# Query projections in array tiles ahead of attention, first rotations without VectorE

### What does this kernel compute?

```python
q_lat = rmsnorm(hidden_states @ q_a_w, q_a_norm_w)                       # 1024 x 192
q = (q_lat @ q_b_w).reshape(b, s, H, QKD).transpose(0, 2, 1, 3)          # H = 32, QKD = 128 + 64
q_nope, q_pe = (q[..., :NOPE], q[..., NOPE:])
ckv = hidden_states @ kv_a_w
kv_lat, k_pe = (ckv[..., :KV_RANK], ckv[..., KV_RANK:])                  # KV_RANK = 64
kv = (rmsnorm(kv_lat, kv_a_norm_w) @ kv_b_w).reshape(b, s, H, NOPE + VD).transpose(0, 2, 1, 3)
q_pe = rope_interleaved(q_pe, pos)
k_pe = rope_interleaved(k_pe[:, None, :, :], pos)
scores = (jnp.einsum('bhqd,bhkd->bhqk', q_nope, k_nope) + jnp.einsum('bhqd,bhkd->bhqk', q_pe, k_pe)) * QKD ** (-0.5)
idx_scores = ...                      # an index with 16 heads of 128
_, topk_idx = jax.lax.top_k(idx_scores, TOPK)                            # TOPK = 128 of 1024 keys
scores = jnp.where(mask[:, None], scores, -jnp.inf)
attn = jax.nn.softmax(scores, axis=-1)
out = jnp.einsum('bhqk,bhkd->bqhd', attn, v).reshape(b, s, H * VD)
return out @ o_w
...
x = x + s * _silu(_L0_ffn_ref(...))
```

### Which lines change?

The projections of all four blocks now stand ahead of attention. In each, the rope and the latent projection of a block are interleaved, and the second contraction (64 rows) uses array tiles: rows 64 to 127 for rope, rows 0 to 63 for latent; the weight products `Wc` are made in two column tiles of 64. The raw rope part of blocks 0 and 1 is copied out of PSUM by ScalarE, its swapped copy is made by two transfers issued by ScalarE, and GpSimd does both multiplications of the rotation; VectorE no longer breaks its top-k for them. The projections of block 3 are parked in SBUF by two ScalarE copies, the gate's exponential stands ahead of these, and blocks 2 and 3 are still rotated by VectorE in attention. Ten of the 32 normalizations (`norm`) go to ScalarE. PSUM banks and the three lists are laid out anew.

```diff
+        parked = [hreg[:, :, :].rearrange("p a n -> p (a n)")[:, k:k + BP * P] for k in (0, 3 * VOW)]
...
-        CB, PB = (6, 6, 7, 7), (7, 1, 7, 7)
-        VOB = [7] + [(7, 0, 1)[p % 3] for p in range(NPAIR - 1)]
-        FFNB = 0
+        CB, PB = (6, 0, 3, 4), (7, 1, 7, 5)
+        VOB = [7] + [(2, 6, 0)[p % 3] for p in range(NPAIR - 1)]
+        FFNB = 6
...
-            G.memset(qT[Q2:P, 1, :], 0.0).then_inc(s_zero, 1)
+            G.memset(Wc[Q2:P, :, 1, :], 0.0).then_inc(s_zero, 1)
             pool.wait_ge(s_zero, 1)
-            G.memset(Wc[Q2:P, :, 1, :], 0.0).then_inc(s_zero, 1)
-            pool.wait_ge(s_zero, 2)
 
...
-                m2v = m2[:, :].rearrange("p (h n) -> p h n", h=BP)
-                pool.wait_ge(s_rot, 2 * b + 2)
+                m1v, m2v = (m[:, :].rearrange("p (h n) -> p h n", h=BP) for m in (m1, m2))
+                if b < 2:
+                    pool.wait_ge(s_swap, 32 * (b + 1))
+                    link(G.tensor_tensor(m1v, m1v, ropeC[:, :].unsqueeze(1).broadcast_to([P, BP, P]), ALU.mult))
+                else:
+                    pool.wait_ge(s_rot, 2 * (b - 2) + 2)
                 link(G.tensor_tensor(m2v, m2v, ropeS[:, :].unsqueeze(1).broadcast_to([P, BP, P]), ALU.mult))
                 G.tensor_tensor(m1[:, :], m1[:, :], m2[:, :], ALU.add).then_inc(s_rope, 1)
                 pool.wait_ge(s_rope, b + 1)
 
             def queries(b):
-                rotate(b)
-                low_queries(b, 0, cf, s_ch, s_cl)
+                if b:
+                    rotate(b)
+                low_queries(b, 0, cf if b < 3 else parked[1], s_ch, s_cl)
                 low_queries(b, 1, m1, s_ph, s_pl)
 
 
@@ -456,6 +460,8 @@
             G.tensor_tensor(ro[:, :, :, 0], ro[:, :, :, 0], kt4[:, :, :, 0], ALU.subtract)
...
+            pool.wait_ge(s_ksq, NT)
+            G.tensor_scalar(small[:, 216:224], small[:, 208:216], 1.0 / KVR, EPS, ALU.mult, ALU.add).then_inc(s_kms, 1)
...
+            rotate(0)
...
+            def raw_rope_queries(b):
+
+                act.wait_ge(s_pe, b + 1)
+                if b:
+                    act.wait_ge(s_pl, 2 * b)
+                else:
+                    act.wait_ge(s_krope, 1)
+                copy(m1[:, :], ps[:, PB[b], :]).then_inc(s_raw, 1)
+                act.wait_ge(s_raw, b + 1)
+                for a in range(2):
+                    nc.scalar.dma_start(m2[a:P:2, :], m1[1 - a:P:2, :]).then_inc(s_swap, 16)
+
+            def park_queries(b):
+
+                act.wait_ge(s_pe, b + 1)
+                copy(parked[0], ps[:, PB[b], :]).then_inc(s_park, 1)
+                act.wait_ge(s_c, b + 1)
...
             products(1)
             act.wait_ge(s_kms, 1)
             nc.scalar.activation(small[:, 224:232], small[:, 216:224], ACT.Sqrt).then_inc(s_krt, 1)
+            raw_rope_queries(0)
             latent_queries(0)
             high_latent_queries(0)
 
@@ -634,24 +665,28 @@
             copy(Vhl[:, :, 0, :], kbuf[:, :, 0:KVR]).then_inc(s_vh, 1)
             products(2)
             products(3)
-            rope_queries(0)
             act.wait_ge(s_wkcol, 64)
             vo_products(0, VOB[0])
+            rope_queries(0)
             whole_and_high_keys(0)
             whole_and_high_keys(1)
-            latent_queries(1)
-            high_latent_queries(1)
             whole_and_high_keys(2)
             act.wait_ge(s_ffn, 1)
             copy(zbuf, ps[:, FFNB, :]).then_inc(s_zc, 1)
+            vo_products(1, VOB[1])
+            latent_queries(1)
             whole_and_high_keys(3)
-            for p in range(1, ROPE_AFTER):
+            vo_products(2, VOB[2])
+            raw_rope_queries(1)
+            high_latent_queries(1)
+            for p in range(3, ROPE_AFTER):
                 vo_products(p, VOB[p])
             rope_queries(1)
+            act.wait_ge(s_z, 1)
+            nc.scalar.activation(ebuf, zbuf, ACT.Exp, scale=-1.0).then_inc(s_e, 1)
+            park_queries(3)
             for p in range(ROPE_AFTER, EARLY_PAIRS):
                 vo_products(p, VOB[p])
-            act.wait_ge(s_z, 1)
-            nc.scalar.activation(ebuf, zbuf, ACT.Exp, scale=-1.0).then_inc(s_e, 1)
 
...
+                elif w[0] == "norm":
+                    i = w[1]
+                    act.wait_ge(s_av, LAST_CHUNK[i] + 1)
+                    act.wait_ge(s_rden, i + 1)
+                    if i >= NQ:
+                        act.wait_ge(s_ott, i // NQ)
+                    nc.scalar.activation(On[:, block_of(i), :], ps[:, OBANK, 0:KVR], ACT.Copy, scale=rden[:, i:i + 1]).then_inc(s_on, 1)
...
-                pe = ps[:, PB[b], :]
-                dve.wait_ge(s_pe, b + 1)
-                if b:
-                    dve.wait_ge(s_pl, 2 * b)
+                if b < 3:
+                    pe = ps[:, PB[b], :]
+                    dve.wait_ge(s_pe, b + 1)
                 else:
-                    dve.wait_ge(s_krope, 1)
+                    pe = parked[0]
+                    dve.wait_ge(s_park, 1)
+                dve.wait_ge(s_pl, 2 * b)
                 V.stream_shuffle(m2[:, :], pe, SWAP).then_inc(s_rot, 1)
                 V.tensor_tensor(m1[:, :].rearrange("p (h n) -> p h n", h=BP), pe.rearrange("p (h n) -> p h n", h=BP),
                                 ropeC[:, :].unsqueeze(1).broadcast_to([P, BP, P]), ALU.mult).then_inc(s_rot, 1)
@@ -873,15 +916,9 @@
                 V.max(top8[:, :], acc[:, :]).then_inc(s_top, 1)
                 dve.wait_ge(s_top, 2 * k + 1)
                 V.match_replace(acc[:, :], top8[:, :], acc[:, :], TAKEN).then_inc(s_top, 1)
-                if k == 3:
-
-                    dve.wait_ge(s_ksq, NT)
-                    V.tensor_scalar(small[:, 216:224], small[:, 208:216], 1.0 / KVR, EPS, ALU.mult, ALU.add).then_inc(s_kms, 1)
                 if k == 4:
                     dve.wait_ge(s_krt, 1)
                     V.reciprocal(small[:, 232:240], small[:, 224:232]).then_inc(s_krec, 1)
-                if k in (5, 9):
-                    rotate((k - 5) // 4)
                 dve.wait_ge(s_top, 2 * k + 2)
...
                 for h in range(BH):
-                    mm(ps[:, WCB[b % 2][0], h * KVR:(h + 1) * KVR], w[:, h, 0:P], w[:, h, QR:QR + KVR])
+                    for a in range(2):
+                        half = slice(a * KVR, (a + 1) * KVR)
+                        mm(ps[half, WCB[b % 2][0], h * KVR:(h + 1) * KVR], w[:, h, half], w[:, h, QR:QR + KVR])
                 for k in range(BH // 2):
                     for a, h in enumerate((k, k + BH // 2)):
                         last = mm(ps[a * Q2:(a + 1) * Q2, WCB[b % 2][1], k * KVR:(k + 1) * KVR], w[:, h, P:QR], w[:, h, QR:QR + KVR])
                 last.then_inc(s_wc, 1)
-
-            def project(bank, w):
-
-                for p in range(BP):
-                    cols = slice(p * P, (p + 1) * P)
-                    mm(ps[:, bank, cols], w[:, 0, cols], qT[:, 0, :], True, False)
-                    last = mm(ps[:, bank, cols], w[:, 1, cols], qT[:, 1, :], False, True)
-                return last
-
-            def rope_queries(b):
-                pe.wait_ge(s_pairw[b % 2], 16 * (b // 2 + 1))
-                if b == 1:
-                    pe.wait_ge(s_ckvc, 2)
-                elif b == 2:
-                    pe.wait_ge(s_voc, EARLY_PAIRS)
-                elif b == 3:
-                    pe.wait_ge(s_cf, 3)
-                project(PB[b], pairw[:, b % 2]).then_inc(s_pe, 1)
-
-            def latent_queries(b):
-                pe.wait_ge(s_wcc, 3 * (b + 1))
-                if b == 1:
-                    pe.wait_ge(s_cf, 1)
-                elif b:
-                    pe.wait_ge(s_rot, 2 * b + 2)
-                project(CB[b], Wc[:, b % 2]).then_inc(s_c, 1)
 
...
+            def both_queries(b):
+
+                w, wc = pairw[:, b % 2], Wc[:, b % 2]
+                pe.wait_ge(s_pairw[b % 2], 16 * (b // 2 + 1))
+                pe.wait_ge(s_wcc, 3 * (b + 1))
+                if b == 1:
+                    pe.wait_ge(s_ckvc, 2)
+                elif b == 2:
+                    pe.wait_ge(s_voc, 1)
+                    pe.wait_ge(s_ktf, 2)
+                elif b == 3:
+                    pe.wait_ge(s_ktf, 4)
+                for p in range(BP):
+                    cols = slice(p * P, (p + 1) * P)
+                    mm(ps[:, PB[b], cols], w[:, 0, cols], qT[:, 0, :], p == 0, False)
+                    mm(ps[:, CB[b], cols], wc[:, 0, cols], qT[:, 0, :], p == 0, False)
+                for p in range(BP):
+                    cols = slice(p * P, (p + 1) * P)
+                    rope = mm(ps[:, PB[b], cols], w[Q2:P, 1, cols], qT[Q2:P, 1, :], False, p == BP - 1)
+                    latent = mm(ps[:, CB[b], cols], wc[0:Q2, 1, cols], qT[0:Q2, 1, :], False, p == BP - 1)
+                rope.then_inc(s_pe, 1)
+                latent.then_inc(s_c, 1)
 
             products(0)
             products(1)
-            pe.wait_ge(s_zero, 2)
-            rope_queries(0)
-            latent_queries(0)
-            rope_queries(1)
```

(143 more changed lines are left out.)

### What did one profiled run look like?

How to read it: one execution, slowest core, us unless ns; L and a number is a source line. 1 busy time by engine, 2 the same in 40 slices (tenths; PEclk the granted TensorE clock), 3 DMA queues, 4 the chain that set the end, 5 groups by cost and what they waited for, 6 DMA issues and landing times.

```text
span 189.9 us, 4195 instructions; the slowest of 8 cores (189.0 to 189.9 us)
## 1 busy us (share of the span) xinstructions
PE 179.4 (94%) x1499; PEld 143.5 (76%) x1499; DVE 153.0 (81%) x372; ACT 128.2 (67%) x281; POOL 49.3 (26%) x54
## 2 busy tenths in 40 slices
PE   6967999999999999989897999999999999999993
PEld 6844759998889999963232889898888888689662
DVE  2688676339999999999999639978898999989753
ACT  2145824238886477789989898899896885578510
POOL 8000000000000261499896537534600000000000
PEclk9999999999999999999999999999999999999999
DMA  6999989989981059979360130000000000000001
GB/s 134 301 307 331 320 295 404 336 275 338 350 290 65 0 185 294 289 231 295 123 209 40 36 121 0 5 0 0 3 2 3 0 3 0 2 3 2 3 0 55
DMA packets 7668, 26.83 MB, mean 141 GB/s; under 512 B 1248, under 2 KB 2528, under 8 KB 6496
## 3 DMA queue, kind: packets, MB, share of 16 engines
q1 hardware_dynamic: 7648, 26.56, 42.5%
HBM read 26.17 MB, written 0.39 MB: 140 GB/s over the span
## 4 chain that ended last, share of the span: by engine, by line
PE 80%; ACT 9%; DVE 4%; DMA 4%; issue 2%; SPq 0%; ACTq 0%
PE ps L962 68%; PE ps L1214 9%; DMA xreg<-in_x 4%; ACT Qh L496 2%; ACT ireg L620 1%; PE ps L987 1%; ACT treg L496 1%; ACT treg L615 1%; PE ps L1234 1%; DVE small L731 1%; DVE Sm L905 1%; ACT Wc L496 1%; DVE pairw L946 0%; ACT xreg L510 0%; DVE m L868 0%
## 5 line engine op out<-in xcount | busy, mean ns | idle before, releaser
L496 ACT ACTIVATE treg<-ps 128x384 f16<-128x384 f32 (+4 forms) x56 | 26.8, 501 | 9.8 <-PE ps L1214 6.3
L905 DVE CUSTOM_DVE_ANT_0 Sm<-ps,xreg 128x128 f32<-128x128 f32 (+7 forms) x32 | 24.0, 751 | 6.3 <-PE ps L962 4.5
L661 ACT ACTIVATE treg<-Sm,nmax 128x128 f32<-128x128 f32 (+7 forms) x32 | 24.7, 772 | 4.0 <-PE ps L1214 3.4
L928 DVE TENSOR_TENSOR treg<-ps,treg 128x384 f16<-128x384 f32 (+3 forms) x48 | 25.8, 545 | 1.3 <-ACT treg L496 1.2
L1214 PE MATMUL ps<-ident,treg 128*128 128x128 f32 x144 | 22.5, 277 | 0.2 <-ACT treg L661 0.2
L962 PEld LDWEIGHTS ps<-Vhl,treg 128*128 128x128 f16 x432 | 17.3, 98 | 5.5 <-issue 4.4
L962 PE MATMUL ps<-Vhl,treg 128*128 128x64 f16 x432 | 19.7, 193 | 0.5 <-DVE On L913 0.5
L873 DVE MAX8 top<-acc 128x8 f32<-128x1024 f32 x16 | 19.6, 1227 | 0.5
L875 DVE MATCH_REPLACE8 acc<-top,acc 128x1024 f32<-128x1024 f32 x16 | 19.3, 1209 | 0.0
L962 PE MATMUL ps<-KTh,Qh 128*128 128x512 f32 (+3 forms) x48 | 19.1, 397 | 0.0
L962 PE MATMUL ps<-KTl,Qh 128*128 128x512 f32 (+3 forms) x48 | 17.7, 368 | 0.0
(11 more groups left out here) (178 smaller groups left out, 366.8 us busy)
## 6 DMA issues: line engine op xcount, KB each, us to landing
ireg<-in_iqw SPq DMA_DIRECT2D x4, 1024.0 KB, 19.2
hreg<-in_headw SPq DMA_DIRECT2D x4, 1024.0 KB, 10.1
ireg<-in_vow SPq DMA_DIRECT2D x5, 576.0 KB, 12.0
spare<-in_vow SPq DMA_DIRECT2D x5, 576.0 KB, 15.7
xreg<-in_x SPq DMA_DIRECT2D x4, 512.0 KB, 9.3
pairw<-in_pairw SPq DMA_DIRECT2D x4, 512.0 KB, 11.4
hreg<-in_vow SPq DMA_DIRECT2D x3, 576.0 KB, 8.2
xreg<-in_WbT SPq DMA_DIRECT2D x1, 1024.0 KB, 13.3
```

Source lines behind the costliest of these rows:

```text
L496: return nc.scalar.activation(out, in_, ACT.Copy)
L661: nc.scalar.activation(Pr[i % 2][:, 0:n], Sm2[i % 2][:, 0:n], ACT.Exp, bias=nmax[:, i:i + 1], scale=-1.0, accum_out=den[:, i:i + 1]).then_ ...
L905: V.tensor_tensor_reduce(Sm2[i % 2][:, 0:n], src, mrep[:, mask_at(b):mask_at(b) + n], -SCALE, 3.0e38, ALU.add, ALU.min, nmax[:, i:i + 1]). ...
L928: V.tensor_tensor(PTl[:, n % NBUF, 0:nb * P], ps[:, BANK["turn", n], 0:nb * P], PTh[:, n % NBUF, 0:nb * P], ALU.subtract).then_inc(s_lo, 1)
```

### How fast was the old version?

| | before |
|---|---|
| median of 3 runs, us | 192.04 (191.70 to 192.32) |
| the profiled execution, us | 191.74 |
| its span on the slowest core, us | 189.9 |
| busy PE / DVE / ACT / POOL, us | 179.4 / 153.0 / 128.2 / 49.3 |
| granted TensorE clock | 0.998 to 1.0 on all cores |
| chain that ended last | PE 80%, ACT 9%, DVE 4%, DMA 4% |
| issue to landing, 576 KB `vow` transfer into `ireg`, median us | 12.0 |

### Did it help?

The kernel now needs 1.8% more time.

The changed kernel takes 195.64 us (median of 6 runs, 194.65 to 197.29) against 192.03 us before: ratio 1.018, 95% interval 1.0147 to 1.0214, so it is 3.5 us slower. The profiled execution took 195.90 us, with a span of 194.1 us on its slowest core, core 7. The spans of the eight cores lie between 190.1 and 194.1 us; before, between 189.0 and 189.9 us. In some executions of the kernels in this document part of the cores ran at a mean clock of 0.85 to 0.90 and the time was 203 to 217 us; all times and ratios here are from the other executions.

A forecast was written before the change was run, and what follows sets the result against it. The prediction took TensorE to set the pace in attention, with TensorE, ScalarE and GpSimd nearly continuously busy before the scores. Its terms, -8 + 4 + 1.5 = -2.5 us on 192.03, gave 189.5 us, range 186.8 to 192.3.

The forecast's parts named there:

- the wait for the swap: Ahead of attention, before GpSimd's rotation of blocks 0 and 1: the sum had no term for the swapping transfers' flight.
- GpSimd's two extra multiplications: Ahead of attention: about 1.3 us each, moving GpSimd's end from 102.8 to 105.4 us, inside the 108 us start of attention.
- strongest way to a slower kernel: Swapping transfers queue behind weight traffic; GpSimd, then ScalarE, start scores some 6 us late, about 195 us; slower had chance 0.14.
- Start of attention: TensorE's projections ahead of attention: plus 5 us net, less 1 for narrower weight products, so 104.2 + 4 = 108.2 us.
- the single microsecond allowed for: Ahead of attention on TensorE: narrower weight products were to save 1 us.
- Attention itself: Four projection blocks leave attention, about 8 us of TensorE less; about 1.5 us comes back as idle start-up waits.
- TensorE sets the pace: In attention TensorE was taken as the limit, busy 20.00 of 20.00 us, against VectorE 17.64 and ScalarE 16.71.
- The shorter top-k: VectorE's top-k ahead of attention becomes 2.5 us shorter, with no gain counted since the mask isn't what comes last.
- the ten normalizations on ScalarE: Moved from VectorE: ease VectorE but add to ScalarE; counted as nothing.

### Why was the prediction wrong?

**The main cause of the slower kernel is the swapping transfer.** The change took 3.5 us more than the kernel before (ratio 1.018). The changed kernel with only the four transfers left out, all its other operations kept, took 0.9947 times the time before; with VectorE rotating blocks 0 and 1 again, inside the top-k, it took 0.9877 times, 189.3 us in the profiled execution. The transfers thus cost about 4.5 us (1.018 - 0.9947 = 0.0233 of 192 us), and the new way to rotate as a whole about 5.8 us (1.018 - 0.9877 = 0.0303, with an uncertainty of some 1.7 us).

**How two transfers of 128 KB come to cost that much.** This is the step of the prediction that failed, the wait for the swap, which it put at nothing. It set GpSimd's two extra multiplications of 1.3 us against its slack and had it done at 105.4 us; no term stood for the flight of the transfers. GpSimd's last low part ended at 110.0 us on the slowest core, 47.2 us after the first MAX8 (forecast 105.4 - 60.8 = 44.6), and with the transfers left out it ended at 41.2, though the two extra multiplications stayed in. The first pair took 6.4 to 9.6 us from issue to landing on the eight cores, where the DMA engines were 0.95 to 1.03 busy (75 to 80 us); the second pair took 2.0 to 2.1 us, on core 7 at 96 us with the engines 0.32 busy. The two pairs are alike in size, shape and queue. No run took the weight traffic away, so that the traffic makes the difference is read from them and not tried. The Trainium skill's page DMA: Bandwidth & Descriptors, section Issuing engines are not separate DMA queues, says that transfers started by any engine run on the same 16 DMA engines and interleave; by it, issuing from ScalarE's queue gives no way past the weights, and the trace agrees, at up to 9.6 us. Its section Anatomy of one DMA — SWDGE (gpsimd) path gives a fixed cost of about 2.0 us for transfers that GpSimd issues; those here were issued by ScalarE, and the 2.0 us of the second pair are close to it.

GpSimd had almost no slack to lose: before, it ran from 78.3 to 102.8 us with no gap above 0.4 us. In the changed kernel it waited 4.3 to 6.3 us for the first swap, and everything behind stood in its list and in ScalarE's. On the slowest core the high parts of block 1 on ScalarE began at 104.44 us; with VectorE's rotations, at 97.71 on a core whose top-k began 1.8 us earlier. Behind them in ScalarE's order stand the table load and exponential (1.9 us), two parked copies and six `vo` evictions that TensorE needs as free banks. So the first masked scores came 49.1 to 51.9 us after the start of the top-k; before it was 46.7, and with only the transfers left out 46.3 to 46.5.

**The prediction named this course and gave it 0.14.** Its strongest way to a slower kernel was just this queueing, with scores 6 us later than forecast and about 195 us; it happened, at 195.64, with a delay of 2.8 to 5.5 us. The row for it was at hand: a DMA share of 0.98 in the very window in which the swap had to fly, and 12.0 us for a weight transfer. The prediction put what it read from this row into a chance; it belonged into the sum as a wait at full traffic.

**The clock added to it on some cores.** On core 1 TensorE stood idle for half of a window, waiting for ScalarE, and the projections right behind ran at the lower of the two levels for a while (windows of core 1 of the changed kernel; columns as in the page, the clock the third number from the end):

```profile
85.00:90.00 5.00, 2.46 (x10) 1.04 (x9) 4.86 (x7) 4.51 (x8) 4.69 (x5) 0.91 0.89 283
90.00:95.00 5.00, 5.00 (x36) 4.08 (x37) 4.86 (x7) 2.90 (x7) 4.68 (x5) 0.74 0.11 44
```

A pair of projection matmuls started every 0.43 us there, at the 1.2 GHz level, against 0.22 at the full 2.4 GHz. Before, the same core was busy 4.95 and 4.45 of 5 us in these windows, at clock 1.00. From GpSimd's first rotation to the first masked scores, this core and core 2 (clock 0.79 and 0.87 in the two windows) took 31.3 to 31.5 us and the other six 30.6, so this is worth 0.7 to 0.8 us on two of eight cores. The kernel's time is that of the slowest core, and in all six executions of the changed kernel that was one with a mean clock of 0.989 to 0.991. Of the eleven executions of the kernel before that were run beside the experiments, two had such a core and took 192.85 and 193.1 us, the other nine 191.67 to 192.19. So the lowered clock may hold about 1 us of the 3.5, and not the rest. Not all of it comes from the swap: with the transfers left out four of five executions had such a core too, and on the slowest core of the traced execution of the changed kernel the clock was down at 10 to 20 us, ahead of the top-k. The Trainium skill's page TensorE: Matmul & The Clock Gate, section Part 1: The HAM clock gate (the "warmup" mystery), says that the gate follows how busy the engine has been and knows the two rates 1.2 and 2.4 GHz; the trace agrees, with a factor of two between 0.43 and 0.22 us.

**What held, and what only came out right.** The prediction's sum for all but the swap was -2.5 us; the kernel with everything of the change but the swap gained 2.4 us (0.6 to 4.1). That the two agree is luck, as both of its terms were about 3 us too large, with opposite signs:

- Start of attention, forecast +4 us for added TensorE work. With VectorE rotating again and the rest of the change in place, TensorE's first item of attention came 0.9 us later than before, counted from the first MAX8 (105.33 - 61.00 = 44.3 against 104.21 - 60.79 = 43.4). The two added blocks take 3.1 us each, as forecast, and the old ones 3.1 instead of 4. But the weight products in column tiles save more than the single microsecond allowed for: the products of all four blocks take 6.3 us, where they took 10.1. In the changed kernel itself the first item came at 112.0 us on the slowest core, 5.8 us later than before by the same count.
- Attention itself, forecast -8 us of work and +1.5 us of idle time coming back. In that same run it took 82.2 us from TensorE's first item to the end of the span instead of 85.7, so -3.5, not -6.5. Taking 5.9 us of the same projections out of the kernel before, with nothing else changed, gave only 1.2 us (0.1 to 2.2). The window read for "TensorE sets the pace" was 130 to 150 us; the projections stood between 104.2 and 124.7 us, mostly in a stretch, 110 to 130, in which ScalarE is busy 18.1 of 20 us. There they filled waits of TensorE, mostly for ScalarE as far as the traces tell.

The shorter top-k brought nothing, as forecast: the mask was ready 41.3 us after the first MAX8 instead of 43.6, and the first masked scores followed it by 7.8 to 10.5 us. With VectorE rotating again the mask was ready at 43.5 us and the scores came at 45.9, 0.8 earlier than before. What the ten normalizations on ScalarE cost or bring wasn't tried alone, nor were the tiles apart from the move of the projections.

### What carries over to other kernels?

What a small transfer inside the core costs can hang on what the DMA engines are doing when it is issued, more than on what it moves (here 6.4 to 9.6 us against 2.0): look up the DMA share of that window before putting one on a chain, and enter its flight at full traffic as a term. Ask how much slack the engine behind it has, and which engine waits for that one in order. And read who sets the pace in the very stretch from which work is taken: TensorE was busy 19.84 of 20 us there, and still 5.9 us less of its work gave only 1.2.

### What was not expected of the hardware?

- One 128 KB half of a swap landed in 2.0 us at a DMA share of 0.32, and in up to 9.6 us at one near 1.
- Splitting f32 matmuls with 64 moving columns into two column tiles of 64 made the products of two blocks faster, 3.02 us instead of 5.06 for the same results, though it takes 96 instructions instead of 64. The weight load of 64 columns takes 137 ns, that of 128 columns 192 ns. The Trainium skill's page TensorEngine Tiling (Array Packing), section Overview, gives a gain of up to twofold for one small dimension; by it the 64-row contractions could take as little as half of their time, and the trace stays within that: 16 of them, in two row tiles, took 1.16 us, and 16 of the 32 full-height ones of a block before about 2.0 us (half of 3.9 to 4.0).
- Half a microsecond of ScalarE's sequencer goes into each transfer that it issues (472 to 620 ns), so a swap, which is two of them, holds ScalarE for 1.1 to 1.2 us.
